# Mixing stage: half sums stored with a column's four slots side by side, summed by one reduce into PSUM, wrapped columns summed from there

## The chip, the cores and the metric

The kernel runs on the 8 cores of one Trainium2 chip. Each core does two of the 16 batch entries and exchanges nothing with the others. The metric is the device time of the slowest core in microseconds; lower is better. A core has five engines that run side by side and meet only at semaphores: TensorE (PE, with its weight loads PEld), VectorE (DVE), ScalarE (ACT), GpSimd (POOL) and SyncE (SP), which here only starts DMAs.

## The reference, cut to what matters

Four layers follow one another: a gated long-convolution mixing, a mixture of experts, an attention and a second feed-forward layer. Only the first concerns the change:

```python
def _L0_xattn_ref(k, v, q, ssm_kernel, D, head_dim):      # k = v = ctx, q = layernorm(x); H = 32 heads of 8 rows, L = 512
    kv = jnp.einsum('bhil,bhjl->bijhl', k_, v_)
    kv_f = jnp.fft.rfft(kv, n=fft_size)
    kernel_f = jnp.fft.rfft(ssm_kernel, n=fft_size)
    y = jnp.fft.irfft(kv_f * kernel_f, n=fft_size)[..., :L]
    out = y + kv * D[None, None, None, :, None]
    out = jnp.einsum('bijhl,bhil->bjhl', out, q_)
...
x = x + jnp.tanh(g_xattn[0]) * _L0_xattn_ref(ctx_2048, ctx_2048, _layernorm(x, axis=-1), L0_xattn_ssm_kernel, L0_xattn_D, 8)
```

For each head and position, output row j is the sum over i of the convolved products (i, j) times the query row i.

## The kernel before, in words

**Stages.** `mix_phase` does the first layer. After it stands a barrier of all engines, then `moe_phase` and `attention_phase` (which holds the second feed-forward layer too). There is no scheduler: each engine has its own instruction list, written out by hand, and runs it in order; semaphores hold an engine until another has counted far enough.

**A head.** Positions lie across the 128 partitions, in four blocks (LB). Since products (i, j) and (j, i) are equal, only the 36 distinct pairs are convolved, for two batch entries side by side: 72 columns a block. A head h takes this path:

- `convolve(h)` on TensorE, line 385: matmuls of `skew` (the head's taps, from DRAM, a ring of 6) with `kv` (the pairs) into one of four banks `psY`.
- `gate(h)` on VectorE, lines 479, 481 and 484: the convolved pairs times the query rows `qq`, into eight slots of 22 columns of `z` (ring of 4). The 16 columns of a slot are 8 rows by 2 batch entries; 6 more hold what runs over the end and has to be wrapped back onto the first 6.
- the half sum on GpSimd, line 281: slots 0 to 3 plus slots 4 to 7, into `zs` (ring of 4), 352 results.
- `sums(h)` on VectorE, two heads behind the gate (LAG): line 493 adds slots 0 and 1 to slots 2 and 3, into `zq`. After each fourth head (a group g, QUAD = 4), line 499 adds the remaining two halves for all four heads into `o`, and line 502 adds the wrapped columns onto the first 6.
- ScalarE, line 357, copies the group's 16 useful columns into `oc`, counted by `oc_ok`.

After half of the heads, and again after all, `rows_back(k)` on TensorE transposes `oc` into the banks `psO`; `add_rows(k)` (line 507) adds them to x; `statistics` and `normalise` then prepare the next layer's normalised rows, which `turn` transposes through the banks `psZ`.

**Other work in the same lists.** On GpSimd, behind the half sums: `products(g)` (lines 242 and 244, the pairs of a later group), `split` (cr_lo line 262 and w_lo line 265, the low parts of later operands, at the heads named in PIECES), `roots` (line 250). On VectorE: `gu_lo` (line 532) after the sums of heads 10 to 13, `r_lo` (line 536), `add_rows(0)` at head 21, `statistics(2)` at 22, `normalise(2)` at 25. On ScalarE: the high parts `gu_hi` (line 341) of four weight pieces, each waiting for its DMA, stand ahead of the first copy into `oc`; `cr_hi` (line 360), which waits for DMAs as well, stands behind the copies of groups 0 and 1.

Of the kernel before, what the change touches and what calls it, by code (L numbers as in the profile page):

```python
# [9 lines left out]
ACT = mybir.ActivationFunctionType  # L10
AX = mybir.AxisListType

P = 128
CORES = 8
B = 16
BC = B // CORES
# [116 lines left out]
def mix_phase(nc, sem, s, d, m, mrows):  # L133
# [8 lines left out]
    RING = 4  # L142
    LAG = 2
    x, ident, mhalf, th, xn_tiles = m["x"], m["ident"], m["mhalf"], m["th"], None
    zhi, zlo, w_hi, w_lo, cr_hi, cr_lo, r_hi, r_lo = (m[n] for n in ("zhi", "zlo", "w_hi", "w_lo", "cr_hi", "cr_lo", "r_hi", "r_lo"))
# [6 lines left out]
    with ExitStack() as ctx:  # L152
# [8 lines left out]
        qq = sb("qq", [P, LB, MH, 2 * PAIRW])  # L161
        z = sb("z", [P, RING, LB, 8, SLOTW]); zs = sb("zs", [P, RING, LB, 4, SLOTW])
        r_raw = sb("r_raw", [P, LB, NE])
        zq = sb("zq", [P, 2, QUAD, LB, 2, SLOTW]); o = sb("o", [P, 2, QUAD, LB, SLOTW]); oc = sb("oc", [P, LB, MH, PAIRW])
        taps_pad = nc.dram_tensor("taps_pad", (MH, PADW), F32, kind="Internal").ap()
        psY = [ps(f"psY{i}") for i in range(4)]
        psQ = [ps(f"psQ{i}") for i in range(2)]
        psO = [ps(f"psO{i}") for i in range(BC)]
        psZ = psQ + psY[0:2]

# [5 lines left out]
        xn_ok = sem("mix_xn_ok"); qt_ok = sem("qt_ok"); qq_ok = sem("qq_ok"); kv_ok = sem("kv_ok"); sq_ok = sem("sq_ok"); gu0_in = [sem(f"gu0_in{k}") for k in range(LB)]; conv_ok = sem("conv_ok")  # L176
        z_ok = sem("z_ok"); half_ok = sem("half_ok"); sum_ok = sem("sum_ok"); join_ok = sem("join_ok"); fold_ok = sem("fold_ok"); oc_ok = sem("oc_ok"); ot_ok = sem("ot_ok")
        x1_ok = sem("x1_ok"); zt_ok = sem("zt_ok"); cr_in = [sem(f"cr_in{b}") for b in range(BC)]; chi_ok = sem("chi_ok"); w_in = sem("w_in"); whi_ok = sem("whi_ok")
# [41 lines left out]
        def _(pool):  # L220
# [56 lines left out]
            for h in range(MH):  # L277
                pool.wait_ge(z_ok, 3 * (h + 1))
                if h >= RING:
                    pool.wait_ge(sum_ok, h - RING + 1)  # L280
                pool.tensor_tensor(zs[:, h % RING], z[:, h % RING, :, 0:4, :], z[:, h % RING, :, 4:8, :], ALU.add).then_inc(half_ok, 1)  # L281
                if h % QUAD == QUAD - 1 and h // QUAD + 2 < MH // QUAD:
                    products(h // QUAD + 2)
                if h in PIECES:
                    split(PIECES.index(h))
                if h == HALF + 7:
                    roots(2)
# [3 lines left out]
        def _(act):  # L291
# [57 lines left out]
            for g in range(MH // QUAD):  # L349
# [6 lines left out]
                heads = slice(QUAD * g, QUAD * (g + 1))  # L356
                act.activation(oc[:, :, heads, :].rearrange("p l h w -> p h l w"), o[:, g % 2, :, :, 0:PAIRW], ACT.Copy).then_inc(oc_ok, 1)  # L357
                if g < BC:
# [17 lines left out]
        def _(pe):  # L376
# [13 lines left out]
            def rows_back(k):  # L390
                pe.wait_ge(oc_ok, MH // QUAD // KC * (k + 1))
                heads = oc[:, :, k * HALF:(k + 1) * HALF, :].rearrange("p l h w -> p l (h w)")
                for b in range(BC):
                    if k > 0:
                        pe.wait_ge(x1_ok, BC * (k - 1) + b + 1)
                    for l in range(LB):
                        mm = pe.transpose(psO[b][:, l * P:(l + 1) * P], heads[:, l, b:P * BC:BC], ident[:])
                    mm.then_inc(ot_ok, 1)
# [14 lines left out]
            for h in range(MH):  # L413
# [5 lines left out]
                if h == HALF + 11:  # L419
                    for n in range(2):  # L420
                        turn(ROWT + n, psZ[n], zt_ok, qq_ok, 2 * ROWT)
            pe.wait_ge(s["clo_ok"], BC * KC)
# [15 lines left out]
        def _(dve):  # L438
# [49 lines left out]
            def sums(h):  # L488
                g, i = divmod(h, QUAD)
                dve.wait_ge(half_ok, h + 1)  # L490
                if i == 0 and g >= 2:
                    dve.wait_ge(join_ok, g - 1)
                dve.tensor_tensor(zq[:, g % 2, i], zs[:, h % RING, :, 0:2, :], zs[:, h % RING, :, 2:4, :], ALU.add).then_inc(sum_ok, 1)  # L493
                if i == QUAD - 1:
                    dve.wait_ge(sum_ok, h + 1)
                    if g >= 2:
                        dve.wait_ge(oc_ok, g - 1)
                    zz = zq[:, g % 2].rearrange("p h l s w -> p (h l) s w")
                    dve.tensor_tensor(o[:, g % 2].rearrange("p h l w -> p (h l) w"), zz[:, :, 0], zz[:, :, 1], ALU.add).then_inc(join_ok, 1)
                    dve.wait_ge(join_ok, g + 1)  # L500
                    oo = o[:, g % 2].rearrange("p h l w -> p (h l) w")
                    dve.tensor_tensor(oo[:, :, 0:WRAP * BC], oo[:, :, 0:WRAP * BC], oo[:, :, PAIRW:], ALU.add).then_inc(fold_ok, 1)  # L502

            def add_rows(k):
                for b in range(BC):
                    dve.wait_ge(ot_ok, BC * k + b + 1)
                    dve.tensor_tensor(x[:, b * KC + k, :], psO[b][:], x[:, b * KC + k, :], ALU.add).then_inc(x1_ok, 1)

# [1309 lines left out]
```

## Time and profile before

| | us |
|---|---|
| three runs | 426.75, 430.28, 442.4 (median 430.28) |
| the profiled execution | 428.0 |
| its span, slowest core (7) | 426.0 |
| spans of the other cores | 417.3 to 425.3 |
| mixing stage, core 7 | the first convolution starts at 16.3, the next stage's first matmul at 103.0 |
| busy over the span | PE 365.6, DVE 280.4, ACT 180.5, POOL 180.5 |

A row of the profile names the line and engine of an instruction, the tile it writes <- the tiles it reads, and the shape (partitions x elements). A time in VectorE's or GpSimd's rows runs from the start to the end of the instruction, waiting for memory included. An idle time is followed by <- and what ended it. Starts of neighbouring instructions may lie a little closer together than their durations, since the end of one overlaps the beginning of the next.

### The profile page before, as it was taken

What the parts mean: (1) busy time and instruction counts of PE and PEld (TensorE: products, weight loads), DVE (VectorE), ACT (ScalarE), POOL (GpSimd) and SP (SyncE); (2) the same over time, 40 slices, a digit from 0 to 9 for tenths busy, and PEclk for the clock granted to TensorE, in tenths of its full rate; (3) what the DMA queues carried; (4) which work ended last, traced back from release to release, by engine and by line L of the source; (5) the groups of instructions that cost most, each with busy time, mean ns of one, the idle gap of its engine ahead of it and who ended that gap; (6) DMA issues with size and microseconds to landing.
All of it is one profiled execution on the core that took longest, in us unless ns stands there. A gap on an engine that the chain in (4) does not pass through costs nothing.

```text
span 426.0 us, 5306 instructions; the slowest of 8 cores (417.3 to 426.0 us)
## 1 busy us (share of the span) xinstructions
PE 365.6 (86%) x1696; PEld 263.6 (62%) x1696; DVE 280.4 (66%) x472; ACT 180.5 (42%) x320; POOL 180.5 (42%) x161
## 2 busy tenths in 40 slices
PE   0596759586999999999999977999989997849896
PEld 0485648474788888888888834654444443247785
DVE  3689998887743637073545678687777761787672
ACT  2252401025422424240341455667766665815370
POOL 4568878944900563031220571001441772372631
PEclk9997988697899999999999988699999998979999
DMA  6999984332294475630051177155556762172231
GB/s 146 177 225 257 231 207 97 77 149 74 83 363 103 119 207 139 200 98 0 15 153 75 45 210 227 49 173 137 133 170 169 167 186 63 25 283 92 107 148 51
DMA packets 25718, 59.95 MB, mean 141 GB/s; under 512 B 4701, under 2 KB 4957, under 8 KB 24919
## 3 DMA queue, kind: packets, MB, share of 16 engines
q1 hardware_dynamic: 23819, 54.79, 45.8%
q10 hardware_dynamic: 1872, 4.82, 3.9%
q8 instruction: 14, 0.23, 0.2%
q14 instruction: 13, 0.11, 0.1%
HBM read 50.23 MB, written 9.08 MB: 139 GB/s over the span
## 4 chain that ended last, share of the span: by engine, by line
PE 59%; DMA 7%; DVE 6%; ACT 2%; issue 1%; SPq 1%; ACTq 0%; DVEq 0%
PE att_psS L1407 7%; PE att_psB L1367 7%; DMA att_qk<-att_mrow 6%; PE att_psO L1326 5%; PE moe_psD L764 4%; PE moe_psD L765 4%; PE moe_psD L766 4%; PE moe_psG L764 3%; PE moe_psU L764 3%; PE moe_psG L765 3%; PE moe_psU L766 3%; PE moe_psU L765 3%; PE moe_psG L766 3%; DVE ffn_gu_lo L1677 1%; PE att_psS L1326 1%
## 5 line engine op out<-in xcount | busy, mean ns | idle before, releaser
L1441 DVE TENSOR_REDUCE att_nmax<-att_psS 128x1 f32<-128x512 f32 x128 | 79.9, 681 | 26.9 <-PE att_psS L1407 26.9
L1307 ACT ACTIVATE att_pt<-att_psB 128x512 f32<-128x512 f32 x128 | 68.9, 596 | 36.8 <-PE att_psB L1367 27.9
L385 PE MATMUL mix_psY<-mix_kv,mix_skew 128*128 128x288 f32 (+3 forms) x256 | 51.9, 364 | 15.2 <-DMA mix_skew<-taps_pad 9.8
L1367 PE MATMUL att_psB<-att_qk 128*128 128x512 f32 x128 | 54.1, 432 | 7.9 <-DMA att_qk<-att_mrow 7.3
L1407 PE MATMUL att_psS<-att_qk 128*128 128x512 f32 x128 | 58.3, 471 | 2.8 <-DMA att_qk<-att_lay 2.1
L385 PEld LDWEIGHTS mix_psY<-mix_kv,mix_skew 128*128 128x128 f32 x256 | 45.9, 216 | 21.5 <-issue 13.4
L667 POOL TENSOR_TENSOR moe_hid<-moe_hid,cwb 128x512 f32<-128x512 f32 x12 | 19.0, 1589 | 76.9 <-DVE moe_hid L892 53.3
L1407 PEld LDWEIGHTS att_psS<-att_qk 128*128 128x128 f32 x128 | 26.1, 205 | 33.0 <-DVE att_nmax L1441 25.1
L892 DVE TENSOR_TENSOR moe_hid<-moe_psU,moe_act_g 128x512 f32<-128x512 f32 x15 | 10.4, 691 | 50.5 <-issue 29.8
L1367 PEld LDWEIGHTS att_psB<-att_qk 128*128 128x128 f32 x128 | 25.3, 200 | 21.9 <-DMA att_qk<-att_mrow 9.2
L281 POOL TENSOR_TENSOR mix_zs<-mix_z 128x352 f32<-128x352 f32 x32 | 31.5, 990 | 16.8 <-DVE mix_z L484 16.7
L723 ACT ACTIVATE moe_act_g<-moe_psG 128x512 f32<-128x512 f32 x15 | 9.0, 599 | 59.9 <-PE moe_psG L766 59.9
L1326 PE MATMUL att_psO<-att_pt,att_va 128*32 128x512 f32 x224 | 29.6, 604 | 0.7 <-ACT att_pt L1307 0.5
L1213 POOL TENSOR_TENSOR att_yo<-att_osb,mbc 128x512 f32<-128x512 f32 x4 | 5.1, 1283 | 47.4 <-ACT att_osb L1266 30.9
L1529 POOL TENSOR_TENSOR ffn_dn_lo<-ffn_dn_raw,ffn_dn_hi 128x512 fp32r<-128x512 f32 x12 | 17.3, 1460 | 13.1 <-ACT ffn_dn_hi L1560 13.1
L493 DVE TENSOR_TENSOR mix_zq<-mix_zs 128x176 f32<-128x176 f32 x32 | 19.8, 624 | 0.0
L357 ACT ACTIVATE mix_oc<-mix_o 128x256 f32<-128x256 f32 x8 | 3.3, 413 | 38.5 <-DVE mix_o L502 38.5
L765 PE MATMUL moe_psD<-moe_dn_lo,moe_h_hi 128*128 128x512 f32 x48 | 19.2, 399 | 0.0
L764 PE MATMUL moe_psD<-moe_dn_hi,moe_h_hi 128*128 128x512 f32 x48 | 18.9, 394 | 0.0
L766 PE MATMUL moe_psD<-moe_dn_hi,moe_h_lo 128*128 128x512 f32 x48 | 18.8, 392 | 0.0
L479 DVE TENSOR_TENSOR mix_z<-mix_psY,mix_qq 128x256 f32<-128x256 f32 x32 | 13.3, 415 | 8.1 <-PE mix_psY L385 6.2
L407 PE MATMUL mix_psQ<-ident,mix_xn 128*128 128x128 f32 x24 | 5.5, 378 | 13.6 <-DVE mix_xn L465 13.6
(281 smaller groups left out, 850.1 us busy)
## 6 DMA issues: line engine op xcount, KB each, us to landing
mix_skew<-taps_pad SPq DMA_DIRECT2D x32, 256.0 KB, 6.1
att_qk<-att_lay SPq DMA_DIRECT2D x31, 208.0 KB
gu_raw<-in_moe_gu SPq DMA_DIRECT2D x4, 1536.0 KB, 7.7
ffn_gu_raw<-in_ffn_gu SPq DMA_DIRECT2D x16, 256.0 KB, 3.9
ffn_gu_raw<-in_ffn_gu SPq DMA_DIRECT2D x8, 512.0 KB, 5.1
moe_dn_raw<-in_moe_dn SPq DMA_DIRECT2D x5, 768.0 KB, 5.2
cwb<-cw_rows SPq DMA_DIRECT2D x12, 256.0 KB
att_lay<-moe_k_hi SPq DMA_DIRECT2D x8, 256.0 KB, 7.3
```

The source lines that it names most:

```text
L281: pool.tensor_tensor(zs[:, h % RING], z[:, h % RING, :, 0:4, :], z[:, h % RING, :, 4:8, :], ALU.add).then_inc(half_ok, 1)
L385: mm = pe.matmul(psY[h % 4][:, lag * PAIRS:LB * PAIRS], skew[:, h % SKEWS, lag * P:(lag + 1) * P], kv[:, g % 2, h % QUAD, 0:LB - lag, :].r ...
L493: dve.tensor_tensor(zq[:, g % 2, i], zs[:, h % RING, :, 0:2, :], zs[:, h % RING, :, 2:4, :], ALU.add).then_inc(sum_ok, 1)
L667: pool.tensor_tensor(hid[:, j % 2, :], hid[:, j % 2, :], cwb[:, u % 2, c, :], ALU.mult).then_inc(hid2_ok, 1)
L764: pe.matmul(o, w_hi, x_hi, start=first, stop=False)
L765: pe.matmul(o, w_hi, x_lo, start=False, stop=False)
L766: return pe.matmul(o, w_lo, x_hi, start=False, stop=last)
L1307: act.activation(pt[:, e % PTS, k, j, :], psB[(8 * e + i) % 3][:], ACT.Exp).then_inc(exp_ok, 1)
L1326: mm = pe.matmul(psOut(g)[2 * HD * h:2 * HD * (h + 1), :], va[:, b, k, h0 + h, :], pt[:, (2 * g + h // 2) % PTS, k, h % 2, :], start=(k == ...
L1367: pe.matmul(psB[n % 3][:], room(e)[:, 1, j, k * P:(k + 1) * P], room(e)[:, 0, j, :], start=True, stop=True).then_inc(b_ok, 1)
L1407: pe.matmul(psS[n % 3][:], room(u)[:, 0, j, k * P:(k + 1) * P], room(u)[:, 1, j, :], start=True, stop=True).then_inc(s_ok, 1)
L1441: dve.tensor_reduce(nmax[:, u % 2, j, k:k + 1], psS[n % 3][:], AX.X, ALU.max, negate=True).then_inc(max_ok, 1)
```

## The change

The half sum writes `zs` in another order: for each column, its four slots lie side by side. A single TENSOR_REDUCE per head sums these four and writes into a PSUM bank; `zq` and the group's joining sum go. `o` now lives in the banks `psQ` (one per parity of the group), which the query transposes used until then. The wrapped columns are summed by a reduce over two elements 16 columns apart, from that bank straight into `oc`; ScalarE copies only the remaining 10 columns. The banks move: the second transposes back go into `psQ`, and the first two transposes of the next layer's rows go into `psO`.

```diff
-        z = sb("z", [P, RING, LB, 8, SLOTW]); zs = sb("zs", [P, RING, LB, 4, SLOTW])
+        z = sb("z", [P, RING, LB, 2 * SUMS, SLOTW]); zs = sb("zs", [P, RING, LB, SLOTW, SUMS])
...
-        psZ = psQ + psY[0:2]
+        psZ = psO + psY[0:2]
+        psBack = (psO, psQ)
+        o = [bank[:, 0:QUAD * LB * SLOTW].rearrange("p (h l w) -> p h l w", h=QUAD, l=LB) for bank in psQ]
...
-                pool.tensor_tensor(zs[:, h % RING], z[:, h % RING, :, 0:4, :], z[:, h % RING, :, 4:8, :], ALU.add).then_inc(half_ok, 1)
+                pool.tensor_tensor(zs[:, h % RING].rearrange("p l w s -> p l s w"), z[:, h % RING, :, 0:4, :], z[:, h % RING, :, 4:8, :], ALU.add).then_inc(half_ok, 1)
...
-                act.activation(oc[:, :, heads, :].rearrange("p l h w -> p h l w"), o[:, g % 2, :, :, 0:PAIRW], ACT.Copy).then_inc(oc_ok, 1)
+                act.activation(oc[:, :, heads, WRAP * BC:].rearrange("p l h w -> p h l w"), o[g % 2][:, :, :, WRAP * BC:PAIRW], ACT.Copy).then_inc(oc_ok, 1)
...
                 pe.wait_ge(oc_ok, MH // QUAD // KC * (k + 1))
+                pe.wait_ge(fold_ok, MH // QUAD // KC * (k + 1))
...
-                    if k > 0:
-                        pe.wait_ge(x1_ok, BC * (k - 1) + b + 1)
                     for l in range(LB):
-                        mm = pe.transpose(psO[b][:, l * P:(l + 1) * P], heads[:, l, b:P * BC:BC], ident[:])
+                        mm = pe.transpose(psBack[k][b][:, l * P:(l + 1) * P], heads[:, l, b:P * BC:BC], ident[:])
...
-                        turn(ROWT + n, psZ[n], zt_ok, qq_ok, 2 * ROWT)
+                        turn(ROWT + n, psZ[n], zt_ok, x1_ok, n + 1)
...
-                if i == 0 and g >= 2:
-                    dve.wait_ge(join_ok, g - 1)
-                dve.tensor_tensor(zq[:, g % 2, i], zs[:, h % RING, :, 0:2, :], zs[:, h % RING, :, 2:4, :], ALU.add).then_inc(sum_ok, 1)
+                if i == 0:
+                    dve.wait_ge(oc_ok, g - 1) if g >= 2 else dve.wait_ge(qq_ok, 2 * ROWT)
+                dve.tensor_reduce(o[g % 2][:, i], zs[:, h % RING], AX.X, ALU.add).then_inc(sum_ok, 1)
                 if i == QUAD - 1:
                     dve.wait_ge(sum_ok, h + 1)
-                    if g >= 2:
-                        dve.wait_ge(oc_ok, g - 1)
-                    zz = zq[:, g % 2].rearrange("p h l s w -> p (h l) s w")
-                    dve.tensor_tensor(o[:, g % 2].rearrange("p h l w -> p (h l) w"), zz[:, :, 0], zz[:, :, 1], ALU.add).then_inc(join_ok, 1)
-                    dve.wait_ge(join_ok, g + 1)
-                    oo = o[:, g % 2].rearrange("p h l w -> p (h l) w")
-                    dve.tensor_tensor(oo[:, :, 0:WRAP * BC], oo[:, :, 0:WRAP * BC], oo[:, :, PAIRW:], ALU.add).then_inc(fold_ok, 1)
+                    first = o[g % 2][:, :, :, 0:WRAP * BC]
+                    both = bass.AP(tensor=first.tensor, offset=first.offset, ap=[list(a) for a in first.ap] + [[PAIRW, 2]])
+                    wrapped = oc[:, :, QUAD * g:QUAD * (g + 1), 0:WRAP * BC].rearrange("p l h w -> p h l w")
+                    dve.tensor_reduce(wrapped, both, AX.X, ALU.add).then_inc(fold_ok, 1)
...
-                    dve.tensor_tensor(x[:, b * KC + k, :], psO[b][:], x[:, b * KC + k, :], ALU.add).then_inc(x1_ok, 1)
+                    dve.tensor_tensor(x[:, b * KC + k, :], psBack[k][b][:], x[:, b * KC + k, :], ALU.add).then_inc(x1_ok, 1)
```

VectorE's list from the gate of head 10 to the first gu_lo, before; the fourth row is the slot sum of head 8, the first of group 2:

```order
L479 TENSOR_TENSOR mix_z<-mix_psY,mix_qq 128x4x4x16 [waits half_ok,conv_ok]
L481 TENSOR_TENSOR mix_z<-mix_psY,mix_qq 128x4x3x16
L484 TENSOR_TENSOR mix_z<-mix_psY,mix_qq 128x4x16
L493 TENSOR_TENSOR mix_zq<-mix_zs 128x176 [waits join_ok,half_ok]
L532 TENSOR_TENSOR gu_lo<-gu_raw,gu_hi 128x768 [waits guhi_ok]
```

The same place with the change (the line numbers of the changed kernel differ by one to three):

```order
L481 TENSOR_TENSOR mix_z<-mix_psY,mix_qq 128x4x4x16 [waits half_ok,conv_ok]
L483 TENSOR_TENSOR mix_z<-mix_psY,mix_qq 128x4x3x16
L486 TENSOR_TENSOR mix_z<-mix_psY,mix_qq 128x4x16
L495 TENSOR_REDUCE mix_psQ<-mix_zs 128x88 [waits oc_ok,half_ok]
L531 TENSOR_TENSOR gu_lo<-gu_raw,gu_hi 128x768 [waits guhi_ok]
```

Nothing changed its place; the sum became a reduce, and its wait for VectorE's own join became one for ScalarE's copy.

## Rows read from the trace of the kernel before

**Rows 1.** A window (length; busy us of PE, PEld, DVE, ACT, POOL; clock, DMA) and a wait

```profile
53.90:92.30 38.40, 28.46 (x140) 24.66 (x140) 34.45 (x92) 4.63 (x9) 31.45 (x30) 0.82 0.55 146
...
POOL mix_zs L281 <- DVE mix_z L484: 16.7, 13, 4.2
```

**Rows 2.** Timeline (start, duration) of VectorE: a head that nothing disturbs

```profile
54.95 0.41 DVE L479 TENSOR_TENSOR mix_z<-mix_psY,mix_qq 128x256 f32<-128x256 f32 x1
55.28 0.34 DVE L481 TENSOR_TENSOR mix_z<-mix_psY,mix_qq 128x192 f32<-128x192 f32 x1
55.55 0.21 DVE L484 TENSOR_TENSOR mix_z<-mix_psY,mix_qq 128x64 f32<-128x64 f32 x1
55.68 0.34 DVE L493 TENSOR_TENSOR mix_zq<-mix_zs 128x176 f32<-128x176 f32 x1
55.94 0.41 DVE L479 TENSOR_TENSOR mix_z<-mix_psY,mix_qq 128x256 f32<-128x256 f32 x1
```

**Rows 3.** Groups of VectorE's instructions by line (busy us, mean ns, idle before)

```profile
L493 DVE TENSOR_TENSOR mix_zq<-mix_zs 128x176 f32<-128x176 f32 x32 | 19.8, 624 | 0.0
L499 DVE TENSOR_TENSOR mix_o<-mix_zq 128x352 f32<-128x352 f32 x8 | 8.4, 1044 | 0.3
L446 DVE BATCH_NORM_STATS2 mix_stats<-x 128x6 f32<-128x512 f32 x8 | 5.2, 681 | 2.3 <-DMA x<-in_x 2.3
L502 DVE TENSOR_TENSOR mix_o<-mix_o 128x96 f32<-128x96 f32 x8 | 3.9, 488 | 0.3
L860 DVE TENSOR_REDUCE moe_rank<-moe_above 128x32 f32<-128x256 f32 x1 | 0.4, 419 | 0.0
```

**Rows 4.** Timelines of VectorE and GpSimd: a slot sum beside GpSimd's work

```profile
33.54 3.13 DVE L493 TENSOR_TENSOR mix_zq<-mix_zs 128x176 f32<-128x176 f32 x1
...
33.98 0.91 POOL L281 TENSOR_TENSOR mix_zs<-mix_z 128x352 f32<-128x352 f32 x1
34.86 1.53 POOL L242 TENSOR_TENSOR mix_kv<-mix_cT 128x768 f32<-128x768 f32 x1
```

**Rows 5.** Timelines of VectorE and GpSimd: the statistics beside a split

```profile
72.71 1.27 DVE L446 BATCH_NORM_STATS2 mix_stats<-x 128x6 f32<-128x512 f32 x2
...
72.51 1.41 POOL L265 TENSOR_TENSOR w_lo<-gu_raw,w_hi 128x512 fp32r<-128x512 f32 x1 [2.02 <-ACT w_hi L363]
```

**Rows 6.** Timelines of ScalarE and TensorE on core 7; last, ScalarE on core 3

```profile
42.37 0.84 ACT L341 ACTIVATE gu_hi<-gu_raw 128x768 fp32r<-128x768 f32 x1 [2.25 <-DMA gu_raw<-in_moe_gu]
43.12 0.40 ACT L357 ACTIVATE mix_oc<-mix_o 128x256 f32<-128x256 f32 x1
...
35.98 1.60 PE L385 MATMUL mix_psY<-mix_kv,mix_skew 128*128 128x288 f32 x8 [2.77 <-DMA mix_skew<-taps_pad]
48.77 1.40 PE L385 MATMUL mix_psY<-mix_kv,mix_skew 128*128 128x288 f32 x7 [1.75 <-DMA mix_skew<-taps_pad]
...
38.12 0.40 ACT L357 ACTIVATE mix_oc<-mix_o 128x256 f32<-128x256 f32 x1
```

**Rows 7.** Timeline of GpSimd: a memset, half sums, a split, a small product

```profile
1.64 1.27 POOL L267 MEMSET mix_z<- 128x1408 f32 x1
...
49.79 2.20 POOL L281 TENSOR_TENSOR mix_zs<-mix_z 128x352 f32<-128x352 f32 x2
51.95 1.28 POOL L262 TENSOR_TENSOR cr_lo<-cwb,cr_hi 128x512 fp32r<-128x512 f32 x1
...
67.86 0.47 POOL L244 TENSOR_TENSOR mix_kv<-mix_cT 128x128 f32<-128x128 f32 x1
...
90.25 1.97 POOL L281 TENSOR_TENSOR mix_zs<-mix_z 128x352 f32<-128x352 f32 x2 [1.48 <-DVE mix_z L484]
```

**Rows 8.** Timeline of TensorE: the last four heads

```profile
83.20 6.31 PE L385 MATMUL mix_psY<-mix_kv,mix_skew 128*128 128x288 f32 x32
```

**Rows 9.** Timeline of VectorE: the last group's end

```profile
92.71 0.52 DVE L499 TENSOR_TENSOR mix_o<-mix_zq 128x352 f32<-128x352 f32 x1
93.27 0.26 DVE L502 TENSOR_TENSOR mix_o<-mix_o 128x96 f32<-128x96 f32 x1
```

More of the change, by code:

```diff
@@ L143, in mix_phase @@
     LAG = 2
+    SUMS = 4
     x, ident, mhalf, th, xn_tiles = m["x"], m["ident"], m["mhalf"], m["th"], None
@@ L161, in mix_phase @@
         qq = sb("qq", [P, LB, MH, 2 * PAIRW])
-        z = sb("z", [P, RING, LB, 8, SLOTW]); zs = sb("zs", [P, RING, LB, 4, SLOTW])
+        z = sb("z", [P, RING, LB, 2 * SUMS, SLOTW]); zs = sb("zs", [P, RING, LB, SLOTW, SUMS])
         r_raw = sb("r_raw", [P, LB, NE])
-        zq = sb("zq", [P, 2, QUAD, LB, 2, SLOTW]); o = sb("o", [P, 2, QUAD, LB, SLOTW]); oc = sb("oc", [P, LB, MH, PAIRW])
+        oc = sb("oc", [P, LB, MH, PAIRW])
         taps_pad = nc.dram_tensor("taps_pad", (MH, PADW), F32, kind="Internal").ap()
@@ L176, in mix_phase @@
         xn_ok = sem("mix_xn_ok"); qt_ok = sem("qt_ok"); qq_ok = sem("qq_ok"); kv_ok = sem("kv_ok"); sq_ok = sem("sq_ok"); gu0_in = [sem(f"gu0_in{k}") for k in range(LB)]; conv_ok = sem("conv_ok")
-        z_ok = sem("z_ok"); half_ok = sem("half_ok"); sum_ok = sem("sum_ok"); join_ok = sem("join_ok"); fold_ok = sem("fold_ok"); oc_ok = sem("oc_ok"); ot_ok = sem("ot_ok")
+        z_ok = sem("z_ok"); half_ok = sem("half_ok"); sum_ok = sem("sum_ok"); fold_ok = sem("fold_ok"); oc_ok = sem("oc_ok"); ot_ok = sem("ot_ok")
         x1_ok = sem("x1_ok"); zt_ok = sem("zt_ok"); cr_in = [sem(f"cr_in{b}") for b in range(BC)]; chi_ok = sem("chi_ok"); w_in = sem("w_in"); whi_ok = sem("whi_ok")
```

## The prediction

> **What bounds the kernel now.** I read four views in this order: the windows and the waits of the mixing stage, VectorE's timeline there, GpSimd's timeline beside it, and then TensorE's and ScalarE's, to see which wait ends last. The change touches only the mixing stage, which runs from about 16 to 102 us; after it one barrier stands, and what follows is TensorE's work, so I take a microsecond won before the barrier as a microsecond of the whole.
>
> In the mixing stage each head h goes convolve (TensorE) -> gate (VectorE) -> half sum (GpSimd) -> sums (VectorE). From 53.9 us (gate of head 14) to 92.3 us (end of the last half sum) VectorE is busy 34.45 and GpSimd 31.45 of 38.4 us [rows 1]. Both look like the bound, but VectorE's time is mostly not its own. A head that nothing disturbs has starts 0.33, 0.27, 0.13 and 0.26 us apart for the three gates (256, 192, 64 elements) and the sum (176), 0.99 us in all [rows 2]. From these, one element costs 1.04 ns and a start 0.065 us. Yet the 32 slot sums of line 493 average 624 ns, with 0.33 when undisturbed, and the group sums of line 499 average 1044 [rows 3]. One took 3.13 us, during which GpSimd ran a half sum and most of a product [rows 4]. So an operation of VectorE with both inputs in SBUF waits while GpSimd is at work. Counted over the stage: 32 x (624 - 330) = 9.4 us, 8 x (1044 - 520) = 4.2 us, 8 x (488 - 260) = 1.8 us, together 15.4 us. Its reverse is that GpSimd waits 16.7 us for gates [rows 1]: each engine holds the other up.
>
> BN_STATS, one SBUF input, did not wait: two took 1.27 us from 72.71 us, beside GpSimd's line 265 [rows 5], against an average of 681 ns each for all eight [rows 3]. A gate, with one input in PSUM and one in SBUF, kept 0.41 throughout.
>
> **The change part by part.**
>
> VectorE, slot sums. Per head one TENSOR_TENSOR of 176 results is replaced by a TENSOR_REDUCE that reads 352. The nearest row is line 860: 256 elements from SBUF in 419 ns [rows 3], as much as a gate of 256. So it reads one element per 1.04 ns, and the new sum should take 0.51 us, 0.43 us from start to start, against 0.25 undisturbed. It has one SBUF input and writes PSUM, so by the BN_STATS row it does not wait. Line 499 (0.56 from start to start when undisturbed [rows 9]) and line 502 (0.26 long, so 0.18 from start to start, as a sum's 0.33 is 0.25) go; a reduce of 192 elements comes, 0.27 plus 0.04 for its own wait. Per group of four: before 4 x 0.25 + 0.04 + 0.56 + 0.18 = 1.78 us undisturbed, now 4 x 0.43 + 0.31 = 2.03. VectorE's own work rises by 8 x 0.25 = 2 us, and up to 15.4 us of waiting goes. Neither is the answer, since the next limit must be found.
>
> GpSimd, half sum. The same 352 additions, each result written 16 bytes from the last. No row has such a write. From below nothing excludes a gain, but the reading side is unchanged, so I put 0. From above: a memset of 1408 elements costs 0.9 ns each [rows 7], and another such pass makes 352 x 0.9 = 0.32 us; doubling the element part of the half sum (0.94 - 0.14) makes 0.8 us. I take 0, because a two-input operation spends 2.2 ns per element on line 262 too (1.28 us for 512 [rows 7]), far above that 0.9 ns for a write, so a slower write has room to hide. Both ends stay for the range.
>
> The new wait. The first slot sum of each group now waits for ScalarE's copy (oc_ok) of two groups ago; before, only the group's end did. It matters for head 8. ScalarE has its copy of group 0 behind four weight splits (line 341), of which the last starts at 42.37, when its DMA lands; the copy runs 43.12 to 43.52 [rows 6]. Head 10's convolution starts at 35.98, held by its taps' DMA, and is over at 37.6 [rows 6], so the new VectorE gates head 10 by 38.3 and then stands 5 us with everything behind that sum. On core 3 the copy starts at 38.12 [rows 6], and there the stand would be nearly nothing. I follow core 7, the slowest.
>
> From 43.5 on, VectorE in order: sum 8 (0.43), gu_lo 0 (768 elements, 0.87 undisturbed), gate 11 (0.73), sum 9, gu_lo 1, gate 12, sum 10, gu_lo 2, gate 13, sum 11, fold 2 (0.31), gu_lo 3. That is 4 x 0.43 + 4 x 0.87 + 3 x 0.73 + 0.31 = 7.7 us, and gu_lo still has two SBUF inputs: its second waits 0.5 for a half sum, the third 0.35, the fourth 0.3 behind cr_lo. GpSimd, blocked by the last one, starts half sum 12 at 52.2 (43.5 + 7.7 + 1.1, within 0.1) instead of 49.8 [rows 7]: 2.4 us **later** than before. TensorE isn't hurt: head 15's taps land at 48.77 either way [rows 6], since the DMA queues are full until then.
>
> GpSimd from half sum 12 to the last. Its list: 20 half sums x 0.94 = 18.8; three pairs of products x (1.53 [rows 4] + 0.5) = 6.1; cr_lo 3 x 1.28 = 3.8; w_lo 3 x 1.4 [rows 5] = 4.2; one root 0.7. Sum 33.6 us [rows 7]. Before it took 49.8 to 92.2, 42.4 us, so 8.8 us are idle or held up. The timeline has gaps of 1.62, 0.93, 2.02, 0.82, 0.26, 0.36 and 1.48, 7.5 together, the 2.02 in [rows 5] and the last in [rows 7], and 1.3 by which single operations ran over. With VectorE at 1.24 us a head ((4 x 0.73 + 2.03)/4) and GpSimd at 33.6/20 = 1.68, GpSimd sets the pace and VectorE's burst at heads 21 and 22 (rows added, statistics, about 3.2 us) is covered by GpSimd's backlog. I leave 0.3 us idle. The last half sum then ends at 52.2 + 33.6 + 0.3 = 86.1 instead of 92.2: **6.1 us**.
>
> Does TensorE allow it? Four heads take 6.31 us at the end [rows 8], 1.58 each. Head 23's half sum would end near 72.7; the root comes 2.75 us later, behind a pair of products; normalising takes some 2.3 us; the transposes behind it end near 78.4, four heads more at 84.7, gate 31 at 85.2. TensorE and GpSimd finish within a microsecond of each other, so a further gain on GpSimd alone would bring nothing there.
>
> The end. After the last half sum: before, sum, group sum 0.52, fold 0.26 [rows 9], copy 0.40 [rows 6]; now a sum 0.51, fold 0.35, copy of 160 instead of 256 elements, some 0.33. It saves about **0.5 us**.
>
> At nothing: the wait of sum 0 for ScalarE's last qq (about 24.6 instead of 23.5 us; head 8's taps hide it, up to 1.1 us otherwise); transposes 4 and 5 in other banks behind the added rows, done 9 us earlier (1.3 us if not); the second transposes back, which no longer wait for x1_ok.
>
> **Sum:** 6.1 + 0.5 = 6.6 us. The profiled execution took 428.0 (span 426.0), so 421.4. The other runs were 426.75, 430.28 and 442.4; the profiled one lies between the two lower, and I forecast 421.5.
>
> **The rivals.**
>
> (A) The strided write costs, ending slower. The place is line 281. Every 0.1 us on it costs 20 x 0.1 = 2 us, so the gain is gone at 0.94 + 0.33 = 1.27 us, just above the one-more-pass price of 1.26 (then 427.8). With the element part doubled (1.74 us) the time is 421.4 + 16 = 437. For it: no row shows such a write; against it: the 2.2 against 0.9 ns above. Chance 0.14, half on each price.
> The Trainium skill, Advanced Engine Details and Errata, section SBUF Cachelines, says that two accesses in one 16-byte line are needed to hide the memory's latency and that a new line on each access is penalised. The new write does just this; no row here shows it, and by that rule case A would hold.
>
> (B) The waits move. Two SBUF inputs remain in gu_lo, r_lo and normalising, and the oc_ok stand may cost more (GpSimd's products for group 4 come late and hold convolution 16). For it: 3.13 us for one wait [rows 4]; against it: only seven such operations remain. Two long waits and an equal idle on GpSimd take 4.5 us: 426. Chance 0.16.
>
> (C) The reduce waits for GpSimd like the sum it replaces; the change doesn't do what it says. Then the 15.4 us stay, and 2 us of own work and part of the 2.4 come on top: 431. Against it: the BN_STATS row. Chance 0.06.
> The Trainium skill, SBUF — State Buffer, section on the shared port pair (the single rule), says that tensor_reduce on this chip never contends. No row has a reduce from SBUF beside GpSimd; by that rule C is out and the sum stays.
>
> (D) More is gained. If the weights land early, as on core 3, the 2.4 us are not lost, and if the slowest core is such a one, 6.6 + 2.4 = 9: 419; with TensorE's granted clock above the mean of 0.82 [rows 1] in the last heads perhaps 417. Chance 0.14.
>
> **How the numbers follow.** Forecast 0.50, with its own range 418.5 to 425 (the stand may be 2.4 more or less, the transfer to the whole not exact); A 0.14, B 0.16, C 0.06, D 0.14. From 416 to 431 leaves out A's upper half, part of C and D's tail, about 0.13. About 2% is what a measurement of this kernel can tell from no change. Faster by more than that needs 419.5 from 428.0 or 421.7 from 430.3: all of D and some 0.4 of the forecast, 0.34. Slower: A's upper half, 0.07. Within: 0.59.
>
> **What the profile after would show.** The reduce at about 0.51 us with little spread; if it spreads up to 3 us, C. Line 281 at 0.93 to 1.0 us; 1.25 or more is A. The first reduce of group 2 late, with VectorE idle before it for the copy of group 0; if there's no such gap, D. GpSimd's idle before half sums falling from 16.7 to under 10 us and almost nothing after head 12; if not, B. The last half sum ending near 86 us on the slowest core. A span that falls by less than the mixing stage does would mean that a later stage waits for something else, the one assumption that no row here tests.

## The result and the profile after

| | before | after |
|---|---|---|
| median of 12 runs | 427.75 | 424.23 |
| the profiled execution | 428.0 | 423.0 |
| its span, slowest core | 426.0 (core 7) | 421.2 (core 4) |
| mean span of the eight cores | 422.1 | 416.8 |
| end of the last half sum, mean (slowest core) | 91.2 (92.2) | 86.0 (89.6) |
| first matmul of the expert stage, mean (latest core) | 102.1 (104.1) | 96.3 (100.0) |

The ratio is 0.991, 95% interval 0.988 to 0.993: about 4.0 us faster, a change within 2%. (The medians of the table lie 3.5 us apart.) The forecast was 421.5, its own range 418.5 to 425. In most executions of the experiments the four cores of one die ran at a granted clock near 0.88 instead of 0.95 and took about 20 us longer, in every kernel; whole times below are of executions in which neither die did, so they are few, and the mixing stage is compared core by core.

The new sum does what was said of it. These are the groups of VectorE, GpSimd and ScalarE on core 4 over the first 100 us (busy us, mean ns, idle before and by whom):

```profile
L495 DVE TENSOR_REDUCE mix_psQ<-mix_zs 128x88 f32<-128x352 f32 x32 | 16.5, 517 | 9.1 <-ACT mix_oc L360 5.0 <-POOL mix_zs L284 4.0
L531 DVE TENSOR_TENSOR gu_lo<-gu_raw,gu_hi 128x768 fp32r<-128x768 f32 x4 | 4.5, 1126 | 0.0
L501 DVE TENSOR_REDUCE mix_oc<-mix_psQ 128x96 f32<-128x192 f32 x8 | 2.9, 357 | 0.3
...
L284 POOL TENSOR_TENSOR mix_zs<-mix_z 128x352 f32<-128x352 f32 x32 | 30.6, 967 | 17.9 <-DVE mix_z L486 17.9
...
L360 ACT ACTIVATE mix_oc<-mix_psQ 128x160 f32<-128x160 f32 x8 | 2.4, 300 | 36.0 <-DVE mix_oc L501 36.0
```

Against [rows 3]: 32 slot sums took 19.8 us, the group sums 8.4 and the wrapped ones 3.9, together 32.1; now 16.5 + 2.9 = 19.4. From half sum 12 to the end of the last one VectorE is busy 29.8 us of 36.2; the window of before in [rows 1] had 34.45 of 38.4. The single reduces do not spread (least, median and greatest ns of the 24 from 40 us on):

```profile
L495 DVE TENSOR_REDUCE mix_psQ<-mix_zs x24: 509/516/528, 45.7 to 89.7; 128x88 f32<-128x352 f32 x24
```

In [rows 4] one slot sum took 3.13 us beside GpSimd's work. The new wait is there too. VectorE, ScalarE and GpSimd on core 4 (start, duration, and in brackets the idle time before and what ended it):

```profile
39.96 0.42 DVE L481 TENSOR_TENSOR mix_z<-mix_psY,mix_qq 128x256 f32<-128x256 f32 x1 [4.10 <-PE mix_psY L388]
40.56 0.21 DVE L486 TENSOR_TENSOR mix_z<-mix_psY,mix_qq 128x64 f32<-128x64 f32 x1
45.74 0.53 DVE L495 TENSOR_REDUCE mix_psQ<-mix_zs 128x88 f32<-128x352 f32 x1 [4.97 <-ACT mix_oc L360]
...
44.61 0.84 ACT L344 ACTIVATE gu_hi<-gu_raw 128x768 fp32r<-128x768 f32 x1 [3.18 <-DMA gu_raw<-in_moe_gu]
45.36 0.28 ACT L360 ACTIVATE mix_oc<-mix_psQ 128x160 f32<-128x160 f32 x1
...
47.94 0.93 POOL L284 TENSOR_TENSOR mix_zs<-mix_z 128x352 f32<-128x352 f32 x1 [6.14 <-DVE mix_z L486]
53.41 2.59 POOL L284 TENSOR_TENSOR mix_zs<-mix_z 128x352 f32<-128x352 f32 x2
```

Head 10 is gated by 40.8, then VectorE stands 4.97 us for the copy, which starts at 45.36 because the last weight split waited for its DMA until 44.61. In [rows 6] these were 43.12 and 42.37. Half sum 12 starts at 53.41; before it was 49.79 [rows 7]. The cores differ: the stand is 5.3, 5.0, 0.4, 3.8, 5.0, 3.9, 1.3 and 2.7 us on cores 0 to 7.

What the prediction did not have is at the end of the stage. TensorE, VectorE and GpSimd on core 4:

```profile
78.71 0.66 PE L409 MATMUL mix_psO<-ident,mix_xn 128*128 128x128 f32 x4 [3.17 <-DVE mix_xn L467]
80.12 0.81 PE L409 MATMUL mix_psO<-ident,mix_xn 128*128 128x128 f32 x4 [0.75 <-DVE mix_xn L467]
80.72 6.95 PE L388 MATMUL mix_psY<-mix_kv,mix_skew 128*128 128x288 f32 x32
...
83.46 0.42 DVE L481 TENSOR_TENSOR mix_z<-mix_psY,mix_qq 128x256 f32<-128x256 f32 x1 [1.09 <-PE mix_psY L388]
...
84.36 0.94 POOL L284 TENSOR_TENSOR mix_zs<-mix_z 128x352 f32<-128x352 f32 x1 [0.43 <-DVE mix_z L486]
85.97 0.94 POOL L284 TENSOR_TENSOR mix_zs<-mix_z 128x352 f32<-128x352 f32 x1 [0.67 <-DVE mix_z L486]
87.53 0.95 POOL L284 TENSOR_TENSOR mix_zs<-mix_z 128x352 f32<-128x352 f32 x1 [0.62 <-DVE mix_z L486]
88.68 0.95 POOL L284 TENSOR_TENSOR mix_zs<-mix_z 128x352 f32<-128x352 f32 x1 [0.20 <-DVE mix_z L486]
```

TensorE stands 3.92 us for normalised rows ahead of the last four heads, and hands these over in 6.95 us (6.31 in [rows 8]). GpSimd, which should have set the pace with almost no gap, has one before each of its last four half sums. The whole list of GpSimd's waits has not shrunk, 17.9 us in 11 waits where [rows 1] had 16.7 in 13: the stand in front of half sum 10 alone is 6.14 of them.

### The profile page after: what moved, and what is told of

The parts are those of the page before. It is cut to its first block, busy times and chain, and to the rows that moved or that the text cites. A ratio compares the mean times of both kernels' runs of the same rounds, so it can differ in the third digit from the quotient of the medians.

```text
span 421.2 us, 5295 instructions; the slowest of 8 cores (412.5 to 421.2 us)
## 1 busy us (share of the span) xinstructions
PE 366.7 (87%) x1696; PEld 264.3 (63%) x1696; DVE 264.6 (63%) x464; ACT 178.9 (42%) x320; POOL 178.0 (42%) x161
## 3 DMA queue, kind: packets, MB, share of 16 engines
q1 hardware_dynamic: 23819, 54.79, 45.4%
## 4 chain that ended last, share of the span: by engine, by line
PE 63%; DMA 6%; DVE 5%; issue 1%; ACT 1%; SPq 1%; ACTq 0%; DVEq 0%
PE att_psS L1406 8%; PE att_psB L1366 7%; PE att_psO L1325 5%; DMA att_qk<-att_mrow 4%; PE moe_psD L764 4%; PE moe_psD L763 4%; PE moe_psD L765 4%; PE moe_psU L763 3%; PE moe_psG L763 3%; PE moe_psG L764 3%; PE moe_psU L765 3%; PE moe_psG L765 3%; PE moe_psU L764 3%; DVE ffn_gu_lo L1676 1%; PE att_psS L1325 1%; PE ffn_psG L1602 1%
## 5 line engine op out<-in xcount | busy, mean ns | idle before, releaser
L388 PE MATMUL mix_psY<-mix_kv,mix_skew 128*128 128x288 f32 (+3 forms) x256 | 54.7, 380 | 12.8 <-POOL mix_kv L247 6.4
L388 PEld LDWEIGHTS mix_psY<-mix_kv,mix_skew 128*128 128x128 f32 x256 | 48.4, 227 | 19.3 <-POOL mix_kv L247 11.2
L284 POOL TENSOR_TENSOR mix_zs<-mix_z 128x352 f32<-128x352 f32 x32 | 30.6, 967 | 17.9 <-DVE mix_z L486 17.9
L1325 PE MATMUL att_psO<-att_pt,att_va 128*32 128x512 f32 x224 | 30.5, 620 | 0.7 <-ACT att_pt L1306 0.5
L495 DVE TENSOR_REDUCE mix_psQ<-mix_zs 128x88 f32<-128x352 f32 x32 | 16.5, 517 | 9.1 <-ACT mix_oc L360 5.0
L360 ACT ACTIVATE mix_oc<-mix_psQ 128x160 f32<-128x160 f32 x8 | 2.4, 300 | 36.0 <-DVE mix_oc L501 36.0
L1676 DVE TENSOR_TENSOR ffn_gu_lo<-ffn_gu_raw,ffn_gu_hi 128x1024 fp32r<-128x1024 f32 x12 | 16.4, 1390 | 0.4 <-ACT ffn_gu_hi L1546 0.3
```

What stands on the lines that cost most here:

```text
L284: pool.tensor_tensor(zs[:, h % RING].rearrange("p l w s -> p l s w"), z[:, h % RING, :, 0:4, :], z[:, h % RING, :, 4:8, :], ALU.add).then_ ...
L388: mm = pe.matmul(psY[h % 4][:, lag * PAIRS:LB * PAIRS], skew[:, h % SKEWS, lag * P:(lag + 1) * P], kv[:, g % 2, h % QUAD, 0:LB - lag, :].r ...
L1325: mm = pe.matmul(psOut(g)[2 * HD * h:2 * HD * (h + 1), :], va[:, b, k, h0 + h, :], pt[:, (2 * g + h // 2) % PTS, k, h % 2, :], start=(k == ...
L1676: dve.tensor_tensor(part("gu_lo", e)[:, k, :], raw("gu", e)[:, k, :], part("gu_hi", e)[:, k, :], ALU.subtract).then_inc(gulo_ok, 1)
```

## The experiments

Two distances on each core turned out to say most, and all means over eight cores below are of these: from the start of half sum 0 to that of half sum 12 (the head of the stage, in which the new wait lies), and from there to the end of the last half sum (the tail).

| kernel | stand for the copy | copy 0 starts | head | tail | last half sum ends |
|---|---|---|---|---|---|
| before | 0 | 41.4 | 29.6 | 42.2 | 91.2 |
| change | 3.4 | 41.9 | 30.6 | 36.0 | 86.0 |
| e6, change again | 3.4 | 39.2 | 28.4 | 36.0 | 83.2 |
| e9, change again | 2.6 | 40.0 | 28.8 | 36.2 | 84.3 |
| e11, copies later | 7.3 | 44.0 | 33.1 | 36.1 | 88.2 |
| e1, copies early | 0 | 31.3 | 28.1 | 36.2 | 83.2 |
| e7, e1 again | 0 | 31.0 | 27.4 | 36.5 | 83.1 |
| e10, e1 again | 0 | 30.8 | 27.6 | 36.2 | 82.8 |
| e2, wait alone | 0.6 | 40.9 | 30.3 | 42.1 | 91.9 |
| e5, old sums, copies early | 0 | 31.2 | 30.2 | 42.3 | 91.7 |
| e3, plain layout | 3.8 | 40.7 | 30.2 | 36.7 | 85.7 |
| e4, short splits | 0 | 30.3 | 25.8 | 34.9 | 79.4 |
| e8, two splits on VectorE | 0 | 31.3 | 28.1 | 34.9 | 82.0 |
| e12, turns last | 0 | 31.9 | 28.5 | 34.4 | 82.6 |

**The new wait taken away.** ScalarE copies groups 0 and 1 ahead of the weight splits 0 and 2:

```diff
+            def copied(g):
+                act.wait_ge(fold_ok, g + 1)
...
             for k in range(LB):
+                if k % 2 == 0:
+                    copied(k // 2)
                 act.wait_ge(gu0_in[k], 16)
...
             for g in range(MH // QUAD):
...
+                if g >= 2:
+                    copied(g)
```

> The changed kernel, with ScalarE's copies of groups 0 and 1 put ahead of the weight splits 0 and 2 that wait for DMAs, so that the first slot sum of group 2 finds its bank free. Theory (the new wait on ScalarE's copy cost about 2.4 to 5 us on the cores whose weights land late, and these are the slowest): VectorE's idle time before the reduce for the copy goes from 5.0 to under 0.5 us, the last half sum ends 3 to 7 us earlier on the slow cores, ratio to the kernel before about 0.979. Rival (taps' DMAs hold TensorE in this stretch anyway, so the stand was covered): last half sum moves by less than 1.5 us, ratio 0.987 to 0.991 as for the change.

The stand is gone, and GpSimd's wait for gates falls to 7.0 to 13.9 us by core. The last half sum ends 2.8 us sooner than after the change on average and 4.8 on the slowest core (84.8). VectorE on core 4, in the place where it stood, goes straight on to sum 8:

```profile
38.62 0.42 DVE L488 TENSOR_TENSOR mix_z<-mix_psY,mix_qq 128x256 f32<-128x256 f32 x1 [4.34 <-PE mix_psY L395]
...
39.23 0.22 DVE L493 TENSOR_TENSOR mix_z<-mix_psY,mix_qq 128x64 f32<-128x64 f32 x1
39.36 0.52 DVE L502 TENSOR_REDUCE mix_psQ<-mix_zs 128x88 f32<-128x352 f32 x1
39.78 1.48 DVE L538 TENSOR_TENSOR gu_lo<-gu_raw,gu_hi 128x768 fp32r<-128x768 f32 x1
```

There is one whole time, 418.35.

**The change and this kernel, twice more.** The same two kernels on one chip, and then on another.

> The changed kernel itself, once more, as the base of the two that follow on the same chip. Both theories: about 4 us (0.9%) under before, last half sum 86.0 on average, first matmul of the expert stage 96.3 on average and about 100 on the latest core.

> The kernel of e1_copies_early once more, with more rounds. Theory (the wait for the copy of group 0 behind late weight splits costs what the trace shows, up to 5 us on the cores whose weights come late, and these are the cores that end last): 3.5 to 5 us under e6_change_again, 7.5 to 9 us (about 2%) under before; first matmul of the expert stage 93.7 on average, 95 to 96 on the latest core. Rival (mixing gains it, but what follows is held by transfers, so the whole does not follow): mixing ends as early, the whole at most 1.5 us under e6_change_again.

> The changed kernel as the base of the next two. Theory (the wait for the copy costs by how late the weights land): half sum 12 starts 28.3 us after half sum 0 on average where the last weight split starts near 38, and 30.6 us after it where it starts near 42. Rival (it is a fixed cost of the order): the same distance however late the weights are.

> The kernel of e1_copies_early again, on the chip of e9_change_third. Theory: half sum 12 starts 27.4 to 28.1 us after half sum 0 however late the weights are; the last half sum ends 0 to 3 us sooner than in e9_change_third, the whole 1 to 4 us. Rival (in the whole the wait does not count): within 1 us of e9_change_third.

In e6 the weights landed earlier, copy 0 started at 39.2 instead of 41.9, and the change alone ended its last half sum at 83.2, as early as e7 (83.1). So the stand's price is not fixed. In e6 and e7 the latest core starts the expert stage at 96.9 and 95.8, 1.1 us apart: the expectation that the three or more microseconds of the first comparison return was wrong for the mixing stage there. In e9 and e10 it is 97.5 and 95.2. Whole times: the change 418.2, 419.4, 421.9, 423.1 (beside 422.0 to 425.8 in its first comparison); copies early 416.6 (beside the 418.35; none in e10). The two lie some 3 us under the median of the four, 420.6, but 418.35 lies above the lowest of the four: so few runs make the sign likely and leave the size open.

**The new wait made longer.** On ScalarE the copy of group g goes behind the split of the context rows:

```diff
             for g in range(MH // QUAD):
+                if g < BC:
+                    act.wait_ge(cr_in[g], 16)
+                    act.activation(cr_hi[:, g], cr[:, g], ACT.Copy).then_inc(chi_ok, 1)
                 act.wait_ge(fold_ok, g + 1)
...
-                if g < BC:
-                    act.wait_ge(cr_in[g], 16)
-                    act.activation(cr_hi[:, g], cr[:, g], ACT.Copy).then_inc(chi_ok, 1)
```

> The changed kernel with ScalarE's copies of groups 0 and 1 put behind its split of the context rows, a further load and 1.06 us of work. Theory (VectorE's wait for that copy is paid in full by everything behind it): VectorE's wait is 2.0 to 5.5 us longer than in e9_change_third, half sum 12 and the last half sum are later by nearly as much (1.5 to 5 us on average), and the whole by 1.5 to 5 us. Rival (the wait is cushioned: TensorE's and GpSimd's own lists set the pace behind it): last half sum within 1 us of e9_change_third.

The stand rises by 4.7 us against e9, the head by 4.2, the last half sum by 3.9; the whole is 425.05 (424.8 to 426.5), 4.4 us over the median of the four runs above. On core 5 ScalarE's copy of group 0 is now behind a load that lands at 45.4:

```profile
45.43 1.06 ACT L360 ACTIVATE cr_hi<-cwb 128x1024 fp32r<-128x1024 f32 x1 [3.17 <-DMA cwb<-in_ctx_rows]
46.39 0.29 ACT L363 ACTIVATE mix_oc<-mix_psQ 128x160 f32<-128x160 f32 x1
...
46.78 0.53 DVE L495 TENSOR_REDUCE mix_psQ<-mix_zs 128x88 f32<-128x352 f32 x1 [8.44 <-ACT mix_oc L363]
```

The cushioned rival falls. The four profiles of kernels with the new wait and this layout give a plain rule: half sum 12 starts 8.07, 8.07, 8.11 and 8.06 us after the copy starts (means over the cores of the change, e6, e9, e11), whatever the stand. Without a stand it starts 27.4 to 28.1 us after half sum 0 (e1, e7, e10). The stand costs what the first exceeds the second by: 2.9 us in the change's first profile, 0.7 in e6, 1.1 in e9, 5.4 in e11. (From each: copy start + 8.1 - start of half sum 0 - 27.7.) The 0.7 and 1.1 are not told from nothing: in e8 and e12, whose edits lie behind half sum 12, the head without a stand is 28.1 and 28.5, so such heads differ by 1.1 us among themselves.

**The wait alone, on the old sums.**

```diff
                 if i == 0 and g >= 2:
                     dve.wait_ge(join_ok, g - 1)
+                    dve.wait_ge(oc_ok, g - 1)
...
-                    if g >= 2:
-                        dve.wait_ge(oc_ok, g - 1)
```

> The kernel before with one part of the change alone: the wait for ScalarE's copy moved from the group's end to its first slot sum. Theory: on cores with late weights VectorE stands about 2 us at head 8's sum (41.4 to 43.5 on core 7 before) and is the engine that sets the pace there, so the slowest core loses 1.5 to 2.5 us, ratio 1.003 to 1.006. Rival (covered by the taps' DMAs): ratio 1.000 and the last half sum where it was.

It shows on four cores only, 1.4, 0.3, 1.7 and 1.1 us (cores 1, 2, 5, 7), and the last half sum ends at 91.9 on average against 91.2. The old kernel reaches sum 8 so late that the copy is nearly there: the stand was made by the faster sums, not by the wait's new place alone.

**The old sums, with the copies early.** Before, with the same `copied` as e1.

> The kernel before with one thing added: ScalarE copies groups 0 and 1 ahead of the first and the third weight split, as in e1_copies_early; the sums are the old ones, with both inputs in SBUF. With e1_copies_early beside it, only the sums differ (reduce of side-by-side slots into PSUM against two additions from SBUF), and no wait for a copy is left in either. Theory (the gain is that VectorE's sums no longer wait while GpSimd works): the old sums don't wait for a copy before a group's last head, so nothing changes against the kernel before: VectorE's waits at L494 and at the join stay at about 15 us, the last half sum ends within 1 us of before on average over the cores (91.2), 8 us after e1_copies_early (83.2), and the whole is within 0.3% of before. Rival (much of the gain of e1 came from ScalarE's order, not from the sums): last half sum on average below 88, whole 3 us or more under before.

Head 30.2, tail 42.3, last half sum 91.7: nothing gained. The old sums wait as before (core 5, busy us and mean ns):

```profile
L500 DVE TENSOR_TENSOR mix_zq<-mix_zs 128x176 f32<-128x176 f32 x32 | 20.0, 630 | 0.0
...
L506 DVE TENSOR_TENSOR mix_o<-mix_zq 128x352 f32<-128x352 f32 x8 | 7.9, 985 | 0.3
```

Between this kernel and e1, e7, e10 only the sums differ, with the layout, the banks and the shorter copy that belong to them, and the last half sum lies 8.4 to 8.9 us apart. This is the full worth of the new sums in the stage. ScalarE's order alone is worth nothing. (Neither this kernel nor e2 has a whole time to compare.)

**The layout alone.** The change with the half sum written contiguously and the reduce reading its four slots 22 columns (88 bytes) apart:

```diff
-                pool.tensor_tensor(zs[:, h % RING].rearrange("p l w s -> p l s w"), z[:, h % RING, :, 0:4, :], z[:, h % RING, :, 4:8, :], ALU.add).then_inc(half_ok, 1)
+                pool.tensor_tensor(zs[:, h % RING], z[:, h % RING, :, 0:4, :], z[:, h % RING, :, 4:8, :], ALU.add).then_inc(half_ok, 1)
...
-                dve.tensor_reduce(o[g % 2][:, i], zs[:, h % RING], AX.X, ALU.add).then_inc(sum_ok, 1)
+                dve.tensor_reduce(o[g % 2][:, i], zs[:, h % RING].rearrange("p l s w -> p l w s"), AX.X, ALU.add).then_inc(sum_ok, 1)
```

> The changed kernel with the half sums written contiguously as before, and the reduce reading its four slots 22 columns apart. Theory (neither the write's nor the read's step costs anything at these sizes): half sum at 0.94 us undisturbed, reduce at 0.51 to 0.53 us, ratio 0.990, the same as the change; the gain is the reduce's, not the layout's. Rival (the layout is needed: a read with a step costs VectorE): the reduce takes 0.7 to 0.9 us, 6 to 12 us more of VectorE's own work, ratio 0.995 to 1.01. If instead the written step cost GpSimd something, its half sum falls below the change's 0.94.

VectorE and GpSimd on core 2:

```profile
L495 DVE TENSOR_REDUCE mix_psQ<-mix_zs 128x88 f32<-128x352 f32 x32 | 24.0, 755 | 5.4 <-ACT mix_oc L360 4.3 <-POOL mix_zs L284 1.1
...
L284 POOL TENSOR_TENSOR mix_zs<-mix_z 128x352 f32<-128x352 f32 x32 | 30.4, 958 | 17.7 <-DVE mix_z L486 17.7
```

GpSimd's strided write costs nothing that shows (958 against 967 ns on average). The reduce takes 755 ns instead of 517, 7.5 us more of VectorE's time over 32. Of this the stage feels about 1.4 us: half sum 12 is 8.3 instead of 8.1 us behind the copy, the tail 36.7 instead of 36.0, and from the last half sum to the expert stage it takes 10.8 instead of 10.35. So the reduce takes what the rival said. The whole is the same within the few runs (421.3 and 423.1), which can't tell 1 to 2 us.

**GpSimd's list made shorter.** e1 with the low part of the context rows on 64 of 512 columns, the rest left at zero (a part of the work left out):

```diff
-                    pool.tensor_tensor(cr_lo[:, b, k], cr[:, b, k], cr_hi[:, b, k], ALU.subtract).then_inc(s["clo_ok"], 1)
+                    pool.tensor_tensor(cr_lo[:, b, k, 0:64], cr[:, b, k, 0:64], cr_hi[:, b, k, 0:64], ALU.subtract).then_inc(s["clo_ok"], 1)
```

> The kernel of e1 in which GpSimd computes cr_lo on 64 of 512 columns only; the rest is set to zero once, before the first half sum, so part of the low products is left out. GpSimd has about 3.9 us less to do between half sums 11 and 19. Theory (GpSimd's list sets the pace from head 12 on): the last half sum ends 3 to 4 us earlier than in e1, ratio about 0.971 if e1 is at 0.979. Rival (with the stand gone TensorE and its taps set the pace): less than 1 us earlier than e1.

The last half sum ends 3.9 us sooner than in e1 on average, as expected, but not for the list alone. The short split takes some 0.5 us instead of 1.27. One of the four lies in the head, so its list is 0.8 us shorter, and the head fell by 2.3; what brought the rest is not shown. The three in the tail save 2.3, of which 1.3 show (34.9): GpSimd's list is felt there, but something else holds the tail as well. The whole, 415.7 to 419.3 in four runs, can't be told from e1's.

**Two splits on VectorE.** The same work, `cr_lo[:, b, 1]` computed by VectorE at heads 17 and 19 instead of by GpSimd at 13 and 18:

```diff
+                if h in (17, 19):
+                    b = (h - 17) // 2
+                    dve.wait_ge(chi_ok, b + 1)
+                    dve.tensor_tensor(cr_lo[:, b, 1], cr[:, b, 1], cr_hi[:, b, 1], ALU.subtract).then_inc(s["clo_ok"], 1)
...
```

> e7_copies_early_again with two of the four low parts of the context rows (1.3 us each on GpSimd) computed by VectorE at heads 17 and 19; the work is the same. Theory (from half sum 12 on GpSimd's list sets the pace): GpSimd's list is 2.6 us shorter, VectorE's 2.3 to 3 us longer in a stretch in which it waits about 3 us for GpSimd and TensorE; the last half sum ends 0.5 to 2 us sooner on average and the whole is 0.5 to 2 us under e7_copies_early_again. Rival (the two engines are already level, and what VectorE takes it loses again, its additions from SBUF waiting for GpSimd): within 0.5 us of e7_copies_early_again, or up to 1.5 us over it.

The tail falls to 34.9 and the last half sum by 1.1 us against e7: as expected in the stage. In the whole, 416.8 and 418.1, nothing can be told. A split took 0.70 us on VectorE and 1.27 on GpSimd.

**TensorE's stand moved.** e1 with the two transposes behind the last convolution:

```diff
-                if h == HALF + 11:
+                if h == MH - 1:
                     for n in range(2):
                         turn(ROWT + n, psZ[n], zt_ok, x1_ok, n + 1)
```

> The kernel of e1_copies_early with TensorE's two transposes of normalised rows put behind convolution 31 instead of behind convolution 27, where TensorE stood 3.2 us for VectorE's normalising in the changed kernel. Theory (the 2 us by which the stretch from half sum 12 to the last half sum is longer than GpSimd's own list are TensorE's: it stands for the normalised rows and hands over heads 28 to 31 late): that stretch falls from 36.0 to 34.0 to 34.7 us on average, the gates of the last four heads no longer wait for TensorE, the first matmul of the expert stage is 1 to 2 us sooner (91.5 to 92.5 on average), the whole 1 to 2 us. Rival (those 2 us are GpSimd's and VectorE's own unevenness at heads 21 to 25): the stretch stays at 35.7 to 36.2, and the idle time only moves to another head.

The tail is 34.4 us (34.2 to 35.0 by core) instead of 36.2 to 36.5, and GpSimd's last five half sums stand almost without a gap (core 3):

```profile
78.55 3.85 POOL L284 TENSOR_TENSOR mix_zs<-mix_z 128x352 f32<-128x352 f32 x4
82.59 0.94 POOL L284 TENSOR_TENSOR mix_zs<-mix_z 128x352 f32<-128x352 f32 x1 [0.19 <-DVE mix_z L493]
```

Because this profile's head was longer (28.5), the last half sum ended only 0.5 us sooner than in e7, and the first matmul of the expert stage, at 93.2 on average, missed the expected 91.5 to 92.5. The whole is 415.6 in the median of five runs (413.6 to 419.6). The one such run of the kernel before beside it took 427.5: this version is faster than both kernels, by some 12 and some 5 us (to the 420.6 above, taken on other chips).

## Why the prediction was right, and where it was off

**The bound (right).** VectorE's sums with two SBUF inputs waited for GpSimd. The sums of 32.1 us fell to 19.4 though a slot sum now runs over 352 elements instead of 176, and with every wait for a copy gone the new sums are worth 8.4 to 8.9 us of the stage (e5 against e1, e7, e10). Of the 15.4 us counted as waiting, a little over half reached the end of the stage, since GpSimd's list is the next limit, as written. gu_lo kept its two SBUF inputs and fell from 1651 to 1126 ns on core 4 all the same.

**The reduce (right in duration and in kind).** 509 to 528 ns, 0.51 forecast; 357 for the fold. Case C is out. The Trainium skill, SBUF — State Buffer, section Who interferes with whom, says that tensor_reduce never contends on this chip; the trace agrees, 528 ns at most beside a GpSimd that is busy most of the time.

**The strided write (right).** Taken at 0, bounds up to 0.8; e3 puts it near 0.01 us for each. Case A is out. The rule of the Trainium skill in Advanced Engine Details and Errata, SBUF Cachelines, under which A would hold, did not show in GpSimd's write. The step does cost where VectorE reads it, 755 against 517 ns, a term that the prediction did not need.

**The new wait (mechanism right, place of the copy off).** VectorE's stand was forecast at 5 us and is 4.97 on core 4. It was followed on core 7 with the copy at 43.12; on the slowest core of the profile after, the weights landed later and the copy started at 45.36. When they land is not a matter of the change: between two profiles of the same kernel the copy moved by 2.8 us on average. From the copy on, 9.1 us to half sum 12 were forecast (43.12 to 52.2) and 8.05 were measured, 1.0 too many.

**GpSimd sets the pace with 0.3 us idle (the step that failed).** The tail was to be 33.6 + 0.3 = 33.9 us and is 36.2 on core 4, 36.0 on average. The list itself was right: on core 4 GpSimd is busy 33.16 us in it. These are that window (length; busy us of PE, PEld, DVE, ACT, POOL) and the two gaps that lie ahead of the last four heads:

```profile
53.41:89.63 36.22, 29.32 (x149) 25.93 (x149) 29.83 (x89) 4.79 (x11) 33.16 (x34) 0.86 0.55 167
...
70.98 1.27 POOL L268 TENSOR_TENSOR w_lo<-gu_raw,w_hi 128x512 fp32r<-128x512 f32 x1 [0.31 <-ACT w_hi L366]
...
73.97 0.94 POOL L284 TENSOR_TENSOR mix_zs<-mix_z 128x352 f32<-128x352 f32 x1 [0.82 <-DVE mix_z L486]
```

The gaps are 0.31, 0.82, 0.43, 0.67, 0.62 and 0.20 us, 3.05 together. The 0.82 is VectorE's burst of added rows and statistics, which was to be covered by GpSimd's backlog; all eight cores have it, and it is there before the change too. The last four, 1.92, follow TensorE's late heads. The prediction had checked TensorE and found it done within a microsecond of GpSimd; it used 1.58 us for each of the last heads, which took 1.74, and let TensorE's list just fit. e12 shows the cause of that part: with the transposes moved, 1.8 to 2.1 us of the tail go, and the 34.4 that stay are the list and the earlier gaps.

**The sum.** On the slowest core: 2.2 us from the later copy, minus 1.0, plus 2.3 in the tail make 3.5, and the last half sum ended at 89.6 where 86.1 was forecast. On the average core the stage gained 5.2 us to the last half sum instead of 6.1.

**The end (right).** 0.5 us was forecast; from the last half sum to the first matmul of the expert stage it takes 10.8 us before and 10.35 after.

**Transfer to the whole (right on average, helped by luck on the slowest core).** The mean span fell by 5.3 us and the mean start of the expert stage by 5.7. On the slowest cores of the two profiles the expert stage starts only 3.1 us sooner (103.0 on core 7, 100.0 on core 4) and the span falls by 4.8: what follows took 323.0 us before and 321.2 after, with nothing changed in it, while the mean over the cores of that part did not fall. So with the last half sum 3.5 us later than forecast, the profiled execution took only 1.6 more than the 421.4 of the sum.

**The base (off).** The sum was made against the profiled 428.0. The ten lower of the twelve runs of before have their median at 426.9, so the base was about 1.1 us above what the kernel before usually takes, and the forecast gain is by as much too large against the medians. The eleven lower runs of the change have theirs at 424.0, 2.8 us under it. So the gain is 2.8 to 4.0 us, by what is compared, where 6.6 was forecast; the time lies in the range, the gain was put too high, by the tail and the base above all.

**What would show it.** "GpSimd's idle falling under 10" was wrong, and a bad sign to have chosen: the stand was itself part of the forecast and adds 6.14 us of idle time to that row. Without it (e1) the row is 7.0 to 13.9, still over 10 on seven of the eight cores, as most of it lies ahead of half sum 12. "Almost nothing after head 12; if not, B" points to B, and part of B's mechanism is what happened: gaps appeared, 1.92 us from TensorE and 0.82 behind VectorE's added rows and statistics. The time lies between the forecast's case and B's 426. Case D's condition, early weights, held in e6 and e9, where the change took 418.2 to 423.1.

## What to carry to other kernels

When an operation is slow only because it waits for a neighbour, changing its kind (one SBUF input, output in PSUM) can win more than its own work costs (no run here separates the one input from the output in PSUM), but count the gain up to the next engine's list, and check every other engine there to a tenth of a microsecond for each item: here TensorE, "within a microsecond", took a quarter of the 8.5 us forecast for the tail. A faster engine reaches its waits sooner: look for what it will now stand at, and put small copies that free a buffer ahead of work that waits for DMA. Where a stand depends on when a load lands, one profile of one core does not price it; all eight cores and a second profile do.

## What was not expected of the hardware

A VectorE reduce of 352 fp32 elements in groups of four took 517 ns with the four side by side and 755 with them 88 bytes apart. GpSimd wrote with a step of 16 bytes as fast as contiguously (967 and 958 ns on average, two profiles apart). The same subtraction of 512 elements took 0.70 us on VectorE and 1.27 on GpSimd.

What stays open: whether gains in the mixing stage beyond e1's (e4, e8) reach the whole; the few runs can't tell 1 to 3 us there.
